# Splitting the attention's score and mix steps on TensorE so that each waits for its own pair of PSUM banks

## The diff under test

No list is put in another order. On PE a `score` step becomes two, `score` (banks 0 and 1) and `more` (banks 2 and 3), which stand next to each other in the lists; `mix` becomes three, `lead` (first part of the matmuls with V), `tail` (transposes of the second pair) and `mix` (the rest), next to each other too. ACT's copy for the second pair is renamed from `mix` to `tail`. What moves are waits:

- `score` waits for the first tile's rotary work of the projections before it, for `soft` of the unit before, and for `kE` and Q as ever. `more` waits for the second tile's work and for `rest` of the unit before.
- `project` waits for each tile on its own: tile 0 for the first copy of `xnT` and for `soft` of the last unit, tile 1 for the second copy and for `rest`. The temporal branch still waits for both copies ahead of tile 0, as its copies interleave.
- In `lead` and `mix` only every second chunk waits for the copy of the transposes.

The lists, one line of each kind (the same edit throughout, in `TAIL` too):

```diff
-        score.s00 glow.s06 head.t10- mix.t10- head.s00 score.s01 out.t10- mix.s00 head.s01 mix.s01 glow.s05
+        score.s00 more.s00 glow.s06 head.t10- lead.t10- tail.t10- mix.t10- head.s00 score.s01 more.s01 out.t10- lead.s00 tail.s00 mix.s00 head.s01 lead.s01 tail.s01 mix.s01 glow.s05
```

The steps:

```diff
                 elif q.step == "project":
-                    if q.scores:
-
-                        pe.wait_ge(score_free, 2 * q.scores)
                     turn_step = STEPS["turn", q.layer, q.kind, q.half, 0]
-                    for t in range(2):
-
-                        wait_read(pe, turn_free, turn_step.turns + t)
                     for t in range(2):
                         cols = xnT[:, q.half * HT + t * BANK:q.half * HT + (t + 1) * BANK]
                         for j, off in enumerate((WK, WQ)):
                             i = q.proj + 2 * t + j
+                            if q.scores and j == 0:
+
+                                pe.wait_ge(score_free, 2 * q.scores - 1 + t)
...
+                            if j == 0:
+
+                                if q.kind == T and t == 0:
+                                    wait_read(pe, turn_free, turn_step.turns + 1)
+                                wait_read(pe, turn_free, turn_step.turns + t)
...
-                elif q.step == "score":
-                    proj = STEPS["project", q.layer, q.kind, q.half, 0]
-
-                    tiles = 1 if q.kind == S and q.group == 0 else 2
-                    pe.wait_ge(rope_sum, proj.proj // 2 + tiles)
-                    for t in range(tiles):
-
-                        wait_read(pe, turn_free, FOLD[proj.proj // 2 + t])
-
-                    pe.wait_ge(rope_done, q.proj)
-                    pe.wait_ge(proj_free, q.proj // 2)
-                    if q.scores:
-                        pe.wait_ge(score_free, 2 * q.scores)
-                    for h in range(2):
-                        pairs = range(2 * h, 2 * h + 2)
...
+                elif q.step in ("score", "more"):
+                    h = int(q.step == "more")
+                    unit = STEPS["score", q.layer, q.kind, q.half, q.group].scores
+                    proj = STEPS["project", q.layer, q.kind, q.half, 0].proj
+                    if h == 0:
+                        tiles = 1 if q.kind == S and q.group == 0 else 2
+
+                        pe.wait_ge(proj_free, q.proj // 2 - 1)
+                        pe.wait_ge(rope_done, q.proj - 2)
+                        if unit:
+                            pe.wait_ge(score_free, 2 * unit - 1)
+                        for t in range(tiles):
+
+                            wait_read(pe, turn_free, FOLD[proj // 2 + t])
+                        pe.wait_ge(rope_sum, proj // 2 + tiles)
+                    else:
+
+                        pe.wait_ge(proj_free, q.proj // 2)
+                        pe.wait_ge(rope_done, q.proj)
+                        if unit:
+                            pe.wait_ge(score_free, 2 * unit)
+                    pairs = range(2 * h, 2 * h + 2)
...
-                        wait_read(pe, turn_free, (head if h == 0 else q).turns + k // 2)
-                        unit = q.smalls + k // per_unit
+                        unit = lead.smalls + k // per_unit
                         bank = small_bank(unit) if h == 0 and k % per_unit == 0 else small[:, unit % 2, :]
+
+                        if k % 2 == 0:
+                            wait_read(pe, turn_free, (head, tail)[h].turns + k // 2)
```

More of the change, by code:

```diff
@@ L90 @@
 TAKES = {
-    "PE": ("glow", "turn", "values", "project", "fold", "score", "head", "mix", "out", "logits", "place", "tick"),
+    "PE": ("glow", "turn", "values", "project", "fold", "score", "more", "head", "lead", "tail", "mix", "out", "logits", "place",
+           "tick"),
     "DVE": ("stats", "normal", "final", "project", "soft", "rest", "divide", "out", "rank", "place", "origin", "tick", "merge"),
-    "ACT": ("normal", "turn", "values", "part", "soft", "rest", "head", "mix", "out", "rank", "tick"),
+    "ACT": ("normal", "turn", "values", "part", "soft", "rest", "head", "tail", "out", "rank", "tick"),
     "POOL": ("stats", "project", "bias", "send", "tick"),
@@ L115 @@
     "ACT": """
-        head.t10- mix.t10- soft.s00 head.s00 rest.s00 out.t10- soft.s01 mix.s00 head.s01 rest.s01 mix.s01
+        head.t10- tail.t10- soft.s00 head.s00 rest.s00 out.t10- soft.s01 tail.s00 head.s01 rest.s01 tail.s01
         out.s00 normal.s10 turn.s10 normal.t00 turn.t00 values.t00 part.s10 values.s10 soft.s10 part.t00
-        rest.s10 head.s10 mix.s10 soft.s11 rest.s11 head.s11 soft.t00 mix.s11 out.s10 rest.t00 head.t00 mix.t00
+        rest.s10 head.s10 tail.s10 soft.s11 rest.s11 head.s11 soft.t00 tail.s11 out.s10 rest.t00 head.t00 tail.t00
         normal.t10 turn.t10 out.t00 part.t10 normal.s00+ turn.s00+ values.t10 soft.t10 part.s00+ values.s00+
@@ L130 @@
     "PE": """
[L131 to L136, removed]
+        head.t10-@0 score.s00@0 more.s00@0 glow.s12@0 lead.t10-@0 tail.t10-@0 mix.t10-@0 score.s01@0 more.s01@0 out.t10-@0 head.s00@0 lead.s00@0 tail.s00@0 mix.s00@0 head.s01@0
+        glow.s05@0 lead.s01@0 tail.s01@0 mix.s01@0 glow.s11@0 out.s00@0 turn.s10@0 project.s10@0 turn.t00@0 fold.s10@0 project.t00@0
+        values.t00@0 score.s10@0 more.s10@0 values.s10@0 fold.t00@0 score.s11@0 more.s11@0 glow.s02@0 head.s10@0 lead.s10@0 tail.s10@0 mix.s10@0 score.t00@0 more.t00@0
+        head.s11@0 lead.s11@0 tail.s11@0 mix.s11@0 out.s10@0 glow.s06@0 glow.s18@0 head.t00@0 glow.s08@0 lead.t00@0 tail.t00@0 mix.t00@0 turn.t10@0
+        project.t10@0 out.t00@0 fold.t10@0 glow.s03@0 values.t10@0 score.t10@0 more.t10@0 turn.e00@0 logits.e00@0
+        head.t10@0 place.e00@0 glow.s00@0 glow.s04@0 lead.t10@0 tail.t10@0 mix.t10@0 glow.s14@0 out.t10@0 turn.e10@0 logits.e10@0
         place.e10@0
@@ L198 @@
 USES = {"project": (4, 0, 0, 0), "values": (0, 0, 0, 2), "score": (0, 1, 0, 0), "turn": (0, 0, 2, 0),
-        "fold": (0, 0, 2, 0), "head": (0, 0, 2, 0), "out": (0, 0, 2, 2), "logits": (0, 0, 0, 1), "place": (0, 0, 0, 1)}
+        "fold": (0, 0, 2, 0), "head": (0, 0, 2, 0), "tail": (0, 0, 2, 0), "out": (0, 0, 2, 2), "logits": (0, 0, 0, 1), "place": (0, 0, 0, 1)}
 def group_of(i):
@@ L230, in numbered @@
             seen[step] = seen.get(step, 0) + 1
-            takes = (0, 0, 2, 2 if kind == S else 4) if step == "mix" else USES.get(step, (0, 0, 0, 0))
+            takes = (0, 0, 0, 2 if kind == S else 4) if step == "lead" else USES.get(step, (0, 0, 0, 0))
             if step == "tick":
@@ L1078, in _ @@
                 elif q.step == "divide":
-                    mix = STEPS["mix", q.layer, q.kind, q.half, q.group if q.kind == S else 0]
+                    mix = STEPS["lead", q.layer, q.kind, q.half, q.group if q.kind == S else 0]
                     first = mix.smalls + (0 if q.kind == S else 2 * q.group)
```

85 lines of the change are left out of this document (45 added, 40 removed).

## What the kernel has to compute

```python
for i in range(4):
    x_s = attention(layernorm(x) by places, 8 heads of 16, rotary)        # "spatial"
    x_t = attention(layernorm(x + x_s) by time steps, same heads)         # "temporal"
    x = layernorm(x_s + x_t) + x
# attention: softmax(rotary(q) @ rotary(k).T * 16**-0.5) @ v, then @ w_out + b_out
t = t + experts(layernorm(t))        # top 2 of 8, gelu, weights from a softmax
```

## Where the time went without the edit

| | us |
|---|---|
| median of 3 runs | 675.54 (675.03 to 677.36) |
| span of the profiled execution | 672.1 |
| PE busy | 547.4, 81% of the span |
| DVE busy | 454.7, 68% |
| ACT busy | 306.2, 46% |
| POOL busy | 248.8, 37% |

### Profiler output for the unedited kernel

One profiled execution on the slowest core, in us unless ns is written; L12 is line 12 of the kernel. 1 busy time (PEld: TensorE's weight loads), 2 busy tenths in 40 slices (PEclk: granted clock), 3 DMA queues, 4 the chain that ended last, 5 costly groups with the idle time before them and its releaser, 6 DMA issues.

```text
span 672.1 us, 21383 instructions
## 1 busy us (share of the span) xinstructions
PE 547.4 (81%) x8984; PEld 431.2 (64%) x8984; DVE 454.7 (68%) x1336; ACT 306.2 (46%) x507; POOL 248.8 (37%) x197
## 2 busy tenths in 40 slices
PE   0888898897888877978988788789887735999992
PEld 0575576566746755666567466646765635999991
DVE  5577665957877578488675776977569676444444
ACT  1454834266457332844754347457435313343330
POOL 6403600432145032502620415145014173777652
PEclk9979979889899897999999979999899585999997
DMA  5000007600000000000001000000000013151314
GB/s 134 1 2 1 2 3 222 248 2 5 14 2 2 25 10 3 2 18 1 3 3 33 2 3 3 17 1 3 3 1 3 2 50 109 46 149 53 106 38 140
DMA packets 17425, 24.71 MB, mean 37 GB/s; under 512 B 2578, under 2 KB 12180, under 8 KB 17268
## 3 DMA queue, kind: packets, MB, share of 16 engines
q1 hardware_dynamic: 14836, 18.17, 8.8%
q0 software_dynamic: 2496, 5.18, 2.3%
HBM read 17.12 MB, written 9.33 MB: 39 GB/s over the span
## 4 chain that ended last, share of the span: by engine, by line
PE 63%; DVE 17%; ACT 10%; issue 6%; POOL 2%; DMA 1%; DVEq 0%; SPq 0%; ACTq 0%
PE turn L677 8%; PE small L815 8%; PE score L785 7%; PE score L745 7%; PE score L905 6%; PE small L917 6%; PE small L726 4%; PE turn L694 4%; PE turn L755 4%; PE turn L757 3%; PE small L852 3%; ACT probT L625 3%; ACT xnT L588 2%; DVE stats L939 2%; DVE prob L1074 2%
## 5 line engine op out<-in xcount | busy, mean ns | idle before, releaser
L498 POOL TENSOR_TENSOR rstd<-veps,mhalf 128x8 f32<-128x8 f32 x28 | 46.4, 1657 | 247.7 <-DVE veps L979 247.7
L625 ACT ACTIVATE probT<-turn 128x512 f32<-128x512 f32 x96 | 53.1, 595 | 92.5 <-PE turn L677 92.3
L1072 DVE TENSOR_REDUCE top<-score 128x16 f32<-128x1024 f32 (+1 forms) x48 | 58.6, 1220 | 43.8 <-PE score L785 43.8
L785 PE MATMUL score<-kE,qT 32*32 32x64 f32 (+1 forms) x3072 | 56.9, 258 | 16.7 <-issue 10.5
L785 PEld LDWEIGHTS score<-kE,qT 32*32 32x32 f32 (+1 forms) x3072 | 47.8, 121 | 30.9 <-issue 28.1
L677 PE MATMUL turn<-ident,prob 128*128 128x128 f32 x384 | 59.5, 305 | 2.7 <-ACT prob L619 2.4
L1074 DVE TENSOR_TENSOR prob<-score,top 128x1024 f32<-128x1024 f32 x48 | 58.8, 1225 | 1.6
L619 ACT ACTIVATE prob<-prob 128x1024 f32<-128x1024 f32 x48 | 50.1, 1057 | 10.0 <-DVE prob L1074 9.8
L548 POOL DMA_INDIRECT answers<-y_sb,home x46 | 44.9, 976 | 23.8 <-DVE y_sb L1208 16.4
L612 ACT ACTIVATE kE<-turn,hmask 128x512 f32<-128x512 f32 x64 | 39.9, 686 | 28.9 <-PE turn L757 28.6
L815 PE MATMUL small<-v_s,probT 128*64 128x34 f32 x1024 | 42.4, 240 | 11.7 <-ACT probT L625 6.2
(11 more groups left out here) (126 smaller groups left out, 1059.1 us busy)
## 6 DMA issues: line engine op xcount, KB each, us to landing
w_all<-in_w SPq DMA_DIRECT2D x2, 2048.0 KB, 20.4
dispatched<-in_slots_init SPq DMA_DIRECT2D x2, 1518.0 KB, 10.2
slots<-dispatched SPq DMA_DIRECT2D x6, 396.0 KB, 4.7
pairs<-answers SPq DMA_DIRECT2D x8, 256.0 KB, 3.7
ws<-in_w_s SPq DMA_DIRECT2D x4, 257.0 KB, 2.7
wt<-in_w_t SPq DMA_DIRECT2D x4, 257.0 KB, 2.6
x_in<-in_x SPq DMA_DIRECT2D x2, 512.0 KB, 4.4
vec<-in_vec_in SPq DMA_DIRECT2D x4, 256.0 KB, 4.0
```

Source lines behind the costliest of these rows:

```text
L498: nc.gpsimd.tensor_tensor(rstd[:, q.nth % 4, :], veps[:, q.nth % 4, :], mhalf[:, :], ALU.pow).then_inc(rstd_ready, 1)
L625: nc.scalar.activation(probT[:, q.nth % 2, 2 * k:2 * k + 2, 2 * h:2 * h + 2, :].rearrange("p k g n -> p k (g n)"), turn[:, u % 2, :].rearr ...
L785: last = nc.tensor.matmul(score[b * n:(b + 1) * n, g, c * 2 * n:(c + 1) * 2 * n], qT[rows, tok:tok + n], kE[rows, :, tok:tok + n], start=q ...
L1072: nc.vector.tensor_reduce(tops, mine, AX_X, ALU.max).then_inc(top_ready, 1)
```

## Forecast, written ahead of the run

The order of PE's list was taken to set the time, with PE's waits worth their length. Gains of 2.94 + 0.7 + 0.3 = 3.94 us were to bring 675.54 to 671.6, range 669.6 to 674.5.

## Timing with the edit

Change in run time: -1.0%.

| | before | after |
|---|---|---|
| median of the runs | 675.28 (673.76 to 677.36, 4 runs) | 670.02 (666.27 to 671.71, 4 runs) |
| ratio | | 0.9897, 95% interval 0.987 to 0.9925 |
| span of the profiled execution | 672.1 | 669.9 |

What follows compares the result with a forecast made beforehand.

Steps and rivals of the forecast that it cites:

- The dropped waits: In `mix`, waits for the transposes' copy fall away; waits already over cost nothing, so 0 us gained.
- Place 2: First projection: tile 0 starts after ACT's first copy of `xnT`, 0.7 us gained, bounds 0.4 and 1.7.
- place 1: `score.s10` and `score.s11`, layers 0 to 2: earlier starts, limited by ACT, gain 3 x 0.98 = 2.94 us.
- Place 3: `score.s01` in layer 0: first pair starts at once behind the transposes, 0.3 us gained, bounds 0.1 and 0.3.
- The instruction stream: Rival, chance 0.13: issue stalls in `score.t00` take back place 1's 2.94 us, leaving 0.7 + 0.3: 674.5.
- Satisfied waits are not free: Rival, chance 0.08: at 0.075 us each, the 24 sets added in score units cost 1.8 us: 673.4.
- Slower: Rival, chance 0.05: satisfied waits cost 0.15 us for each of 24 + 16 sets, 6.0 lost: 677.6.
- It does not do what it says: Rival, chance 0.02: at the places changed, the waits named were not those that ended last: 675.5.
- More comes through: Rival, chance 0.12: first projection gains 1.7, place 1 3 x 1.3, plus 0.3: 5.9 us, so 669.6.

Runs made afterwards that it cites:

- the whole: The changed kernel with all parts of the change, run five times against the kernel before: ratios 0.9897, 0.9897, 0.9887, 0.9891 and 0.9882.
- mix waits: Kernel before with only the doubled waits of `mix` dropped, so that every second chunk waits for the transposed copy: 676.3 us, ratio 1.0002.
- projections: Kernel before with only the projections' waits taken tile by tile: 676.19 us, ratio 1.0001.
- place 1: Kernel before with only `score.s10` and `score.s11` of every layer split: 673.78 us, ratio 0.9971.
- the table's first fourteen kernels: Runs against the kernel before: changed kernel repeated, its parts singly and in combination, and with PE's instructions moved by 64: ratios 0.9882 to 1.0011.
- the two controls: The kernel before, unchanged, run against itself twice: 676.47 and 676.07 us, ratios 1.0005 and 1.0012.
- the other units: Kernel before with all score units split except the spatial branch's half 1 (`score.s10`, `score.s11`): 677.07 us, ratio 1.0011.

## Afterwards

### Why the prediction was right in kind and short in size

The mechanism held: the waits went, ACT came late next, and the shift was carried on. What failed are terms of the sum. The dropped waits were put at nothing, from one row of a spatial unit, where the runs show that what PE reads between the work that comes last and its matmul costs 0.09 to 0.11 us at each place, some 2.1 us in all. Place 2 was put at 0.7 and measured 1.7, place 1 at 2.94 and measured 3.4. A slip in the sum is without weight: 0.70 + 0.29 is 0.99, not 0.98.

With the runs there are 20 profiles, some with a part of the change and some without it. A stretch at one place, measured from one instruction of ACT or DVE to another, is the same in nearly all profiles of a kind, so the places can be added up though whole executions differ by 2 us and more.

**Place 1: right, and 0.45 larger.** From the start of DVE's last rotary product to the start of `divide` the stretch is 13.33, 13.34 and 13.31 us in layers 0 to 2 in the mean of seven profiles without the split. In the four that have it with the old waits of `mix` it is 12.24, 12.15 and 12.20: 1.09 + 1.19 + 1.11 = 3.39 us, for 2.94. The step that was short is the one on ACT: its 0.29 of idle went as forecast, but the copies also begin 0.12 sooner than the end that the profile gives the exponential, when they do not have to wait. In the nine profiles that also have the new waits of `mix` the stretch is 12.14, 12.11 and 12.12, another 0.22 in all. There PE starts 0.10 sooner behind the copies (0.85 to 0.90 from their start in the other eleven, 0.76 here); that belongs to the waits (below). In layer 3 the stretch is 16.17 without the split and 16.17 with it: nothing, as forecast; it is 16.07 with the new waits of `mix`.

**Place 2: 1.0 too low, 1.7 for 0.7.** From ACT's first copy of `xnT` to its first `kE` it is 9.25 in the mean of eight profiles without tile-by-tile projections (8.64 to 9.99) and 7.56 in twelve with it (6.98 to 8.41): 1.69, standard error 0.21. That is the upper bound. PE's 0.96 of idle ahead of the passes is gone in full, not the 0.8 that I took; and the passes, which I had costed as if the time at the slow rate were fixed, are shorter: 5.7 in the mean of the eight (5.1 to 6.5), 5.0 in the mean of the twelve (4.4 to 5.8). PE in another execution of the whole:

```profile
17.29 1.94 PE L678 MATMUL turn<-ident,x_nrm 128*128 128x128 f32 x8 [8.25 <-DVE x_nrm L1024]
19.25 4.72 PE L748 MATMUL score<-xnT,ws 128*128 128x512 f32 x8
23.81 1.02 PE L758 MATMUL turn<-rope,ident 128*128 128x512 f32 x2
```

The granted clock of that stretch is 1.00 in the record in both kernels, so it does not explain the slow passes; what does stays open.

**Place 3: 0.3,** the idle time that is gone, as forecast by the row; in the runs it can't be told.

**The dropped waits: 0 was wrong, 1.1.** The earlier trace rows are of a spatial unit whose waits were long over, and there nothing changes: 32 matmuls take 1.17 in every kernel. In the temporal units it does. PE in `lead.t00` and at the end of `mix.t00` of layer 0 in the kernel before:

```profile
108.36 1.02 PE L815 MATMUL small<-v_t,probT 128*32 128x68 f32 x32 [0.45 <-DVE x_sum L986]
...
112.08 1.34 PE L815 MATMUL small<-v_t,probT 128*32 128x68 f32 x64 [0.70 <-DVE o_nrm L1089]
```

and in the kernel with the dropped waits alone:

```profile
107.60 0.94 PE L816 MATMUL small<-v_t,probT 128*32 128x68 f32 x32 [0.45 <-DVE x_sum L987]
...
111.24 1.25 PE L816 MATMUL small<-v_t,probT 128*32 128x68 f32 x64 [0.70 <-DVE o_nrm L1090]
```

0.09 is gone from each, in `lead` with one wait dropped, at the end of `mix` with two. In the whole the same 0.09 goes another way at the end of `mix` (layer 1; 0.70 and 1.34 before, as in layer 0):

```profile
235.86 1.34 PE L832 MATMUL small<-v_t,probT 128*32 128x68 f32 x64 [0.61 <-DVE o_nrm L1105]
```

The values are the same in nearly all temporal units of a kind: 1.25 after an idle time of 0.70 in the three kernels that drop the waits and keep their order, 1.34 after 0.61 in the nine with the waits of the change. From the work that is waited for to the end of the matmuls it is 1.49 before and 1.40 in both. With four `lead` of half 0 and eight `mix` that makes 12 x 0.09 = 1.1 us. The Trainium skill's "Advanced Engine Details and Errata", Network/Comms (50 to 100 ns for reading a semaphore), agrees with this 0.09 and not with the spatial rows. The prediction took one row for all units where the trace of before held temporal ones too.

**A step that was not seen at all: what PE still has to read behind the wait that comes last.** In `lead` the wait for the bank of `small` now stands ahead of the wait for ACT's copy, not behind it. PE at `lead.t10` of layer 0, kernel with the dropped waits alone, then the kernel after:

```profile
153.99 0.72 PE L816 MATMUL small<-v_t,probT 128*32 128x68 f32 x32 [0.45 <-ACT probT L625]
```

```profile
152.24 0.72 PE L832 MATMUL small<-v_t,probT 128*32 128x68 f32 x32 [0.34 <-ACT probT L626]
```

The order in the program is not the whole of it: at the end of `mix` the late wait moved ahead of one that is over, and PE starts sooner there too (0.61 for 0.70). What the traces show is this. A matmul's weight load carries one wait itself; further waits stand ahead of it in instructions that do nothing but wait (EVENT_SEMAPHORE, 0.05 us each). In these two rows the first kernel has two of them behind the end of ACT's copy, as the kernel before has, and the second has one. In all 20 profiles, where a matmul with V waits over 0.25 us for ACT or DVE, it starts 0.05 or 0.06 us after the end of that work with no such instruction in between (370 cases), 0.14 or 0.15 with one (231 of 264), and 0.25 or 0.26 with two (137 of 155). The dropped waits of the temporal units fit the same rule: they left the late wait to the weight load itself.

In six places of the program the idle time falls from 0.45 to 0.34, and behind some of these the matmuls take 0.02 to 0.03 longer: some 0.55 us in all. To this come the 0.22 at place 1 and about 0.08 at each of the three `lead.s00` of layers 1 to 3 (there PE starts 0.26 and 0.05 after its two releases, 0.15 and 0.14 before): some 1.0 us. No run tried the order alone, so this is read from profiles.

**The sum by places:** 3.4 + 1.7 + 0.3 + 1.1 + 1.0 = 7.5 us, a ratio of 0.9889. The five ratios of the whole have a mean of 0.9891 (7.4 us). So the missing 3.5 us are: 0.45 at place 1, 1.0 at place 2, 1.1 for dropped waits, 1.0 for what is read behind the last one. The kernels with more than one part agree with the sums in the table. Three single parts (mix waits, projections, place 1) gained less in their runs than their places say, two of them by a little more than the interval allows. Taken together the runs bear the places out: one amount for each part, fitted to the 240 executions of the table's first fourteen kernels, of the two controls and of the kernel before on their chips, gives 3.2 us for place 1, 1.0 for the other units, 1.4 for the projections, 1.1 for the dropped waits and 0.8 for what is read behind the last wait, 7.4 in all (standard errors 0.4 to 0.65). The kernels scatter about this fit a little more than single executions explain. Why stays open, and so does why the profiles of the two kernels differ by less (4.7 us) than their places and their runs.

One thing that hides 1.6 us is at hand: the same stretch can fall to either granted clock. These rows give busy time and, third from the end, the clock, before and then after; in the earlier slice PE was busy for 1.71 of 3.80 us in both.

```profile
37.47:44.30 6.83, 6.83 (x112) 6.10 (x111) 4.81 (x4) 3.13 (x5) 0.00 (x0) 0.50 0.01 2
32.50:36.30 3.80, 1.71 (x23) 1.35 (x16) 3.73 (x4) 1.45 (x2) 0.42 (x1) 1.00 0.00 0
```

```profile
37.47:44.30 6.83, 4.92 (x105) 4.22 (x99) 6.65 (x12) 3.49 (x6) 0.00 (x0) 1.00 0.01 2
32.50:36.30 3.80, 1.71 (x15) 1.39 (x13) 3.73 (x4) 1.35 (x2) 0.00 (x0) 1.00 0.00 0
```

0.50 is 1.2 GHz, 1.00 is 2.4 GHz. Other profiles of the whole have the 0.50 here too, and one of the kernel before has not, so it is no effect of the change. Between that one and the first, from `score.s01` to the start of `mix.s01`, the kernel before takes 7.91 us without and 9.48 us with the lower clock.

**The rivals.** *The instruction stream* does not take the gain back: the stall in `score.t00` of layers 0 to 2 was 1.1, 1.5 and 1.1 to 1.3 in three profiles of the kernel before and 0.8 to 1.6 in five of the whole, and moving the blocks changed nothing. *Satisfied waits are not free* had the right price, 0.075, in the temporal units, and the wrong sign: of the sets that the change adds only eight stand in temporal units (0.3 to 0.6 us by that price, not seen apart), and the waits that it takes from behind a late one cost 2.1 us. *Slower* falls with it. *It does not do what it says* falls with the waits that are gone. *More comes through* (669.6) was the nearest, with 1.7 at place 2 as it said; its 3.9 for place 1 was above the 3.4, and it had nothing for the waits of `mix`, so that it came near is in part luck.

### What to carry to other kernels

Follow a wait to what is late next, and add the idle time of that engine too; this worked to within a fifth here. At a place where an engine waits, count what it still has to read once the last work is done: here each further instruction that only waits put the start of PE off by 0.09 to 0.11 us, so drop waits that are implied, and look in the trace for what stands there. Price waits that are long over by the unit they stand in: nothing that shows between the spatial passes, 0.04 to 0.075 us a set between the shorter temporal ones. One profile against one profile missed by 5 us here (2.2 for 7.2) where single executions of one kernel spread over 5 to 7: compare single places over several profiles, and whole kernels by many runs.

### What the runs showed of the hardware that was not expected

A satisfied set of waits cost 0.005 us (0.03 for six) between matmuls of the spatial score units and 0.04 to 0.075 in the temporal ones. A matmul with V that waited for ACT or DVE started 0.05 to 0.06 us after the end of that work, 0.14 to 0.15 with one instruction that only waits in between, 0.25 to 0.26 with two. The first eight projection passes took 4.4 to 6.5 us in different executions at a recorded clock of 1.00, where the later ones take 3.67.
